# A fused convolution kernel: projections on TensorE grouped by four sampling steps instead of two

**Trace summary.** How to read it: one execution, slowest core, us unless ns; L and a number is a source line. 1 busy time by engine, 2 the same in 40 slices (tenths; PEclk the granted TensorE clock), 3 DMA queues, 4 the chain that set the end, 5 groups by cost and what they waited for, 6 DMA issues and landing times.

```text
span 905.7 us, 25755 instructions
## 1 busy us (share of the span) xinstructions
PE 763.1 (84%) x10180; PEld 478.7 (53%) x10180; DVE 702.5 (78%) x975; ACT 584.0 (64%) x768; POOL 415.7 (46%) x439
## 2 busy tenths in 40 slices
PE   8798494369699708999999999999999999999996
PEld 7545384254399604545555555555555555555553
DVE  4696452079377827989899899899899899889986
ACT  3504552021434326888888889888879879879884
POOL 7000010000100074767767776776776776777640
PEclk9799878579899958999999999999999999999999
DMA  6000510200054593877886886886787787688650
GB/s 242 1 0 1 107 25 10 41 0 1 0 143 129 163 293 88 255 203 196 232 243 180 230 248 178 221 250 192 208 255 201 198 241 226 182 242 234 183 165 13
DMA packets 95206, 140.78 MB, mean 155 GB/s; under 512 B 42560, under 2 KB 79360, under 8 KB 90704
## 3 DMA queue, kind: packets, MB, share of 16 engines
q1 hardware_dynamic: 82272, 112.44, 42.9%
q0 software_dynamic: 12448, 25.35, 10.6%
q10 hardware_dynamic: 432, 2.21, 0.7%
HBM read 107.96 MB, written 13.63 MB: 134 GB/s over the span
## 4 chain that ended last, share of the span: by engine, by line
PE 65%; DVE 16%; ACT 7%; DMA 5%; issue 3%; SPq 3%; DVEq 0%; ACTq 0%
PE PS L1089 61%; DVE regH L979 4%; ACT regL L679 3%; DVE regL L1027 2%; DVE X L793 2%; PE PS L1387 2%; ACT regW L511 2%; DVE regW L1027 2%; PE PS L1286 2%; SPq L360 1%; DMA cst<-in_const 1%; DMA mix_swap<-regU 1%; ACT PAD L518 1%; DMA u_swap<-regU 1%; ACT regH L511 1%
## 5 line engine op out<-in xcount | busy, mean ns | idle before, releaser
L468 POOL DMA_INDIRECT regW<-patch_table,regW x384 | 383.8, 999 | 132.7 <-issue 107.3
L1089 PE MATMUL PS<-regL 64*128 64x384 f32 x1152 | 228.2, 511 | 18.7 <-DMA regW<-taps 18.7
L1027 DVE SCALAR_TENSOR_TENSOR regW<-regW,PS 128x768 f32<-128x768 f32 x192 | 180.3, 953 | 34.6 <-PE PS L1089 34.4
L1027 DVE SCALAR_TENSOR_TENSOR regL<-regL,PS 128x768 f32<-128x768 f32 x192 | 178.6, 954 | 34.9 <-PE PS L1089 34.6
L679 ACT ACTIVATE regL<-regW,spc 128x768 f32<-128x768 f32 x192 | 174.1, 926 | 46.0 <-PE PS L1089 31.4
L679 ACT ACTIVATE regW<-regW,spc 128x768 f32<-128x768 f32 x192 | 169.9, 925 | 27.5 <-PE PS L1089 23.0
L1089 PEld LDWEIGHTS PS<-regL 64*128 64x128 f32 x1152 | 101.9, 188 | 91.2 <-issue 21.6
L1089 PE MATMUL PS<-regL,regW 64*128 64x384 f32 x384 | 87.9, 535 | 34.6 <-DVE regL L1027 20.9
L1089 PE MATMUL PS<-regL,spc 128*32 128x128 f32 x2560 | 110.4, 277 | 0.2 <-DVE regL L1027 0.2
L1089 PEld LDWEIGHTS PS<-regL,spc 128*32 128x32 f32 x2560 | 80.4, 109 | 52.2 <-issue 50.6
L979 DVE TENSOR_REDUCE regH<-regW 128x192 f32<-128x768 f32 x64 | 96.6, 1509 | 0.0
(11 more groups left out here) (128 smaller groups left out, 784.1 us busy)
## 6 DMA issues: line engine op xcount, KB each, us to landing
regW<-positions SPq DMA_DIRECT2D x32, 1536.0 KB
regL<-positions SPq DMA_DIRECT2D x64, 288.0 KB
patch_table<-regL SPq DMA_DIRECT2D x35, 256.0 KB, 3.2
regW<-patch_table,regW POOLq DMA_INDIRECT x384
regL<-positions SPq DMA_DIRECT2D x64, 96.0 KB
regW<-taps SPq DMA_DIRECT2D x64, 88.0 KB
regL<-taps SPq DMA_DIRECT2D x32, 160.0 KB
regL<-taps SPq DMA_DIRECT2D x32, 144.0 KB
```

The lines of the kernel that those rows point to most:

```text
L468: eng.indirect_dma_start(G[:, u, q * 128:(q + 1) * 128], None, table_d, bass.IndirectOffsetOnAxis(ap=slot[:, u, q:q + 1], axis=0)).then_in ...
L1027: eng.scalar_tensor_tensor(out=e, in0=e, scalar=1.0, in1=PS[:, 2 * v:2 * v + 2, 0:GN], op0=ALU.min, op1=ALU.mult).then_inc(z_ready, 1)
L1089: return eng.matmul(out, lhsT, rhs, start=start, stop=stop)
```

**Starting point.**

| | before |
|---|---|
| median of 3 runs (lowest, highest) | 907.66 us (906.73, 908.2) |
| profiled execution, its own time | 907.7 us |
| its span | 905.7 us |
| mean granted TensorE clock | 0.937 |
| PE (matmul) busy | 763.1 us, 84% |
| DVE busy | 702.5 us, 78% |
| ACT busy | 584.0 us, 64% |
| chain that ended last, by engine | PE 65%, DVE 16%, ACT 7%, DMA 5% |
| DVE's products idle for `rows`, whole span | 34.4 + 34.6 us |
| the same from 700 to 768 us, about four tiles | 4.4 + 1.8 us in 10 waits |
| TensorE's waits for DVE, 700 to 768 us | 2.6 + 1.7 us in 4 waits |

**Task.**

```python
def deform_conv(x, offset, w, b):
    ...
    ys = base_y + ky[None, :, None, None] + off[:, :, 0]
    xs = base_x + kx[None, :, None, None] + off[:, :, 1]
    sampled = bilinear_gather(x, ys, xs)
    out = jnp.einsum('bckhw,ock->bohw', sampled, w.reshape(w.shape[0], C, K))
    return out + b[None, :, None, None]
...
offset = conv2d(dsc, off_w, off_b)
dc = deform_conv(dsc, offset, dc_w, dc_b)
nhwc = dc.transpose(0, 2, 3, 1)
m = nhwc.mean(-1, keepdims=True)
v = nhwc.var(-1, keepdims=True)
ln = (nhwc - m) * jax.lax.rsqrt(v + EPS) * ln_g + ln_b
attn = jax.nn.sigmoid(ln.transpose(0, 3, 1, 2))
return dsc * attn
```

**Change tried.** The block length in TensorE's loop goes from two steps to four. TensorE now issues `rows` for four steps, each still after the product three steps earlier, and then `project` for the same four steps in a row. The transposes of the gathered samples stand behind step 7 and the variance behind step 3, as before; the wait for the copied accumulator, ahead of the tile's first projections, moves from behind step 1 to behind step 3. All sizes and buffers stay.

```diff
-BLK = 2
+BLK = 4
```

**Forecast.** TensorE and DVE together were taken to set the pace of the loop. A pair summed to 34.4 us against 33.8 us, 0.6 us worse, about 10 us over 16 pairs, giving 917 us, 8 times in 10 between 901 and 928 us.

**After the run.** The edit cost 2.5% of the run time.

The change makes the kernel slower: 929.95 us (median of 4 runs, 928.78 to 932.55) against 907.19 us in the same session, a ratio of 1.0254 with a 95% interval of 1.0227 to 1.028. That is 22.8 us more.

The account below looks back on a forecast made before the run.

Parts of the forecast that it names:

- The changeovers between rows and projections are saved, an estimated 37 us of TensorE's time, but they don't set the end.: TensorE's loop: four steps take 4.18 us against 2 x 2.28, 0.38 us less; 37 us only were TensorE alone the path.
- With four steps of projections ahead of it, the rows come later than the three steps of DVE's work that cover them.: Rows after a block: 3.3 to 3.7 us against about 2.6 us of DVE work; new stall at step 11, 0.6 to 0.8.
- ScalarE's (ACT's) chain can make the normalisation late.: Behind DVE's step 7: the block ScalarE's step 8 waits for starts about 1.7 us later, so normalisation can be late.
- A pair takes 34.4 us instead of 33.8 us, 0.6 us more.: Sum of DVE's stalls through two tiles: 0.6 us worse a pair, about 10 us over 16 pairs.
- Four steps of projections take 1.39 us.: End of each four-step block on TensorE: projections of four steps hold it 1.39 us; two steps hold it 0.79 us.
- rows run only three steps ahead of DVE: TensorE's rows in the loop: they may lead DVE by only three steps, about 2.6 us of DVE work.

**Why the prediction was right in direction and wrong in size.**

The main cause of the measured 22.8 us is the middle block of each tile, steps 4 to 7 of 12, in two ways of about equal size: TensorE idles in it and its clock falls to half in every second pair of tiles, and the four steps of projections at its end stand ahead of the rows (the products of TensorE that DVE waits for) of step 11. With that block alone cut back to two steps, and the others left at four, the kernel took 905.17 us, against 907.85 us before the change and 929.95 us with it. With TensorE kept busy by products that nobody reads, and the order unchanged, the clock stayed at 1.00 from 360 to 900 us, and the kernel took 918.68 us.

The prediction said 917 us, between 901 and 928 us, and the time lies above that range. Its steps follow (12 sampling steps make a tile, two tiles a pair):

- *The changeovers between rows and projections are saved, an estimated 37 us of TensorE's time, but they don't set the end.* That they don't is borne out: the time rose although no work was added. With the middle block cut in two, only 2.7 us came out as gain. The size was too high: a block of four without waits held TensorE 4.34 us and not the forecast 4.18, against 4.56 for two blocks of two, so 0.22 us is saved a block, about 21 us over the loop's 96 blocks. The forecast took a step of rows at 0.65 us and 0.19 us for a changeover, from one single step behind a wait of 1.32 us; of four steps of rows in a row each took about 0.72 us.
- *With four steps of projections ahead of it, the rows come later than the three steps of DVE's work that cover them.* Right, and in the places named: DVE's stall at step 1 (0.67 us) went, the one at step 3 rose by 0.35 us in the second tile of a pair (0.3 was forecast) and by 0.41 us in the first, and a new one came at step 11, 0.59 us in the first tile of a pair that kept its clock (0.6 to 0.8). In the second tile it does not show, as DVE waits 0.92 us for ACT shortly before; with the normalisation moved one step later it showed as 0.73 us.
- *ScalarE's (ACT's) chain can make the normalisation late.* It did, by 0.92 us a pair, but this is no cost to add: without that wait the kernel took 927.63 us, as DVE then waits for the rows of step 11. With the middle block cut in two, about 0.9 us a pair of it was still there in a kernel of 905.17 us.
- *A pair takes 34.4 us instead of 33.8 us, 0.6 us more.* Measured 35.1 instead of 34.6 us where the clock stayed up, 0.5 us more. The difference was close, the level 0.7 to 0.8 us low for both.
- *Four steps of projections take 1.39 us.* This is the step that failed. It was worked out from two steps of projections at full clock and used for all blocks; the sum had no term for a fall of the clock. It nearly held in every second pair (1.45 us); in the others TensorE had waited 0.82 and 1.37 us just before, the granted clock fell to 0.50, and the same projections took 2.51 us and the step of rows ahead of them 1.40 instead of 0.85 us. DVE's stall at step 11 grew from 0.59 to 2.21 us, and the pair from 35.1 to 36.7 us. Over the loop that is 12.3 us, which is what the kernel with TensorE kept busy got back between its first normalisation and its last; its 918.68 us is near the 917 us forecast without a fall of the clock.

The prediction let rows run only three steps ahead of DVE, so that TensorE has to wait in the longer block, but it put no cost on that idling. Here it had one, as the burst of projections behind it is on the path. The Trainium skill, "TensorE: Matmul & The Clock Gate", section "Part 1: The HAM clock gate", says that the array's clock passes a gate that lets through all or half of the pulses, by how busy the engine has lately been. The trace agrees: 1.00 or 0.50, the lower one behind waits, and from 360 to 900 us no fall at all where the waits were filled.

Of the 20.0 us between the first and the last normalisation (514.3 against 494.3 us) 12.3 are the clock (514.3 less 502.0), 9.9 the order in the middle block (502.0 less the 492.1, 407.7 to 899.8, with that block cut in two), and the longer first and last blocks give 2.2 back (494.3 less 492.1). The last two shares hold for this way of taking them apart: with the middle block alone at four steps, a pair that kept its clock took 35.9 us, 1.3 above the 34.6 before the change, and the longer first and last blocks then give back 0.8 of it. The other 2.8 us of the 22.8 lie outside this stretch; one more fall of the clock stands ahead of it, and no run took them apart further.

**What to carry to other kernels.**

Work that an in-order engine may do at any time was worth most here as a filler of its waits: before work is gathered into longer blocks to save changeovers, look for the steps in which that engine waits for another, and leave the fillers there. A block can be made longer where the consumer has other work to cover it, and kept short elsewhere; here the first and last blocks could be of four, the middle one not. And a new wait of TensorE is to be priced with the clock at which its next burst may run, not with its idle time alone.

**What the runs showed of the hardware that was not expected.**

The granted clock fell although TensorE was not idle for longer than 1.37 us at a time just ahead of it: waits of 0.82 and 1.37 us with a step of rows between them were enough in one pair and not in the next, where the same waits end at 747.46 and 749.74 us and the clock stayed at 1.00. With the middle block cut in two, one wait of 1.37 us with projections ahead of it brought no fall in any pair of the loop. With the middle block alone at four steps, the same program lost the clock in nearly all pairs of one execution (951.69 us, mean clock 0.912) and gave 930.29 us at 0.936 in another; its four executions spread over 21 us, those of the kernel before over 4. That the falls make this spread is likely, not shown.
